# A shorter root chain in two group norms, a first tile made by three engines, and warming products spread over the statistics

**Profiler page.** The page is one execution under the profiler, slowest core; times in us unless marked ns, Lnnn a source line. Parts: engine busy times, 40 slices in busy tenths (PEclk is TensorE's granted clock), DMA queues, the critical chain, the costliest instruction groups (busy, mean ns, idle before and its releaser), DMA issues.

```text
span 129.3 us, 4788 instructions; the slowest of 8 cores (128.2 to 129.3 us)
## 1 busy us (share of the span) xinstructions
PE 119.2 (92%) x2039; PEld 81.2 (63%) x1868; DVE 95.6 (74%) x407; ACT 90.4 (70%) x169; POOL 44.7 (35%) x81
## 2 busy tenths in 40 slices
PE   2948998999999999997989999999999999999991
PEld 1423553766858676794447777777777777777760
DVE  5878769296998989888785767666676767666662
ACT  4007787899999677996069787795969779595500
POOL 6922948505833033884042113130121313022200
PEclk9998699999999999999999999999999999999997
DMA  4999502210111111100000000001010100101101
GB/s 117 181 301 332 177 10 56 71 51 25 46 41 42 50 31 45 51 5 5 0 0 3 5 0 15 32 5 42 5 42 8 41 3 5 42 5 42 47 0 42
DMA packets 5545, 6.53 MB, mean 50 GB/s; under 512 B 1138, under 2 KB 3892, under 8 KB 5524
## 3 DMA queue, kind: packets, MB, share of 16 engines
q1 hardware_dynamic: 5332, 6.04, 16.2%
q0 software_dynamic: 192, 0.20, 0.6%
HBM read 3.57 MB, written 1.08 MB: 36 GB/s over the span
## 4 chain that ended last, share of the span: by engine, by line
PE 76%; DMA 7%; DVE 6%; POOL 3%; ACT 2%; issue 2%; SPq 2%; DVEq 0%; POOLq 0%; ACTq 0%
PE ps_qk L1029 9%; PE ps_t L1256 7%; PE ps_s L1256 7%; PE ps_v L986 5%; DMA xo<-x_rows 5%; PE ps_o L1256 4%; PE ps_qk L1256 4%; PE ps_x L1256 4%; PE ps_v L1256 4%; PE ps_t L1096 3%; PE ps_o L986 3%; DMA qq<-qkl 2%; PE ps_t L1085 2%; PE ps_s L1203 2%; POOL pl L424 2%
## 5 line engine op out<-in xcount | busy, mean ns | idle before, releaser
L387 POOL TENSOR_TENSOR qkl<-qk,qq 128x512 f16<-128x512 f32 x8 | 9.4, 1171 | 19.2 <-ACT qk L526 11.2
L1289 PEld LDWEIGHTS <-wsh 128*128 128x128 f16 x127 | 12.2, 96 | 0.0
L1281 PEld LDWEIGHTS <-wsh 128*128 128x128 f16 x127 | 12.1, 96 | 0.0
L863 DVE TENSOR_REDUCE nmax<-ps_s 128x8 bf16<-128x1024 f32 x8 | 9.7, 1218 | 2.9 <-PE ps_s L1057 2.9
L447 POOL TENSOR_TENSOR xrl<-xr,xrh 128x128 f16<-128x128 f32 x7 | 2.9, 420 | 24.1 <-ACT xr L595 24.1
L999 PE MATMUL ps_s<-blank 128*128 128x512 f16 x28 | 8.7, 471 | 2.3 <-DVE blank L716 2.3
L595 ACT ACTIVATE xlh<-xo,affine 64x128 f16<-64x128 f32 x15 | 9.1, 604 | 1.4 <-DVE affine L711 1.1
L540 ACT ACTIVATE gst<-gst,eps 128x1 f32<-128x1 f32 x2 | 0.6, 294 | 12.5 <-DVE gst L687 12.5
L595 ACT ACTIVATE xl<-xo,affine 64x128 f32<-64x128 f32 x14 | 8.4, 601 | 0.2
L625 ACT ACTIVATE res<-xo,wtb 64x128 f32<-64x128 f32 x16 | 8.2, 514 | 0.3
L525 ACT ACTIVATE kk<-ps_qk,bqk,scales 128x512 f16<-128x512 f32 x7 | 5.5, 781 | 4.2 <-PE ps_qk L1029 3.5
(11 more groups left out here) (339 smaller groups left out, 517.5 us busy)
## 6 DMA issues: line engine op xcount, KB each, us to landing
raw<-x_taps SPq DMA_DIRECT2D x8, 256.0 KB, 7.8
out<-og SPq DMA_DIRECT2D x8, 132.0 KB, 1.8
xo<-x_rows SPq DMA_DIRECT2D x3, 256.0 KB, 2.9
kk<-kk SPq DMA_DIRECT2D x16, 32.0 KB, 1.9
qq<-qkl SPq DMA_DIRECT2D x16, 32.0 KB, 1.9
kl<-qkl SPq DMA_DIRECT2D x10, 32.0 KB, 1.9
wtb<-w_conv SPq DMA_DIRECT2D x1, 289.0 KB, 6.0
xo<-x_rows SPq DMA_DIRECT2D x2, 128.0 KB, 5.5
```

Of the source, the lines that this page charges most:

```text
L387: nc.gpsimd.tensor_tensor(qkl[s][:], qk[s % 2][:], qq[s][:], ALU.subtract).then_inc(qkl_done, 1)
L863: nc.vector.tensor_reduce(nmax[s][:], ps_s[:], AX_X, ALU.max, negate=True).then_inc(max_done, 1)
L1281: nc.tensor.ldweights(wsh[:, 0, :])
L1289: nc.tensor.ldweights(wsh[:, 0, :])
```

**Timings so far.**

| | before |
|---|---|
| time, median of 3 runs | 130.76 us (130.57 to 130.87) |
| the profiled execution: its time | 131.16 us |
| its span, slowest core (core 0) | 129.3 us |
| spans of the 8 cores | 128.2 to 129.3 us |
| core 1: span | 128.5 us |
| granted TensorE clock, core 0, 11.7 to 13.7 us | 0.53 of full |
| granted TensorE clock, core 0, 13.7 to 16.5 us | 0.73 |
| granted TensorE clock, core 1, 9.5 to 16.5 us | 1.00 |
| busy over the span, core 0: TensorE, VectorE, ScalarE, GpSimd | 92%, 74%, 70%, 35% |

**Computes.**

```python
def _gn(v, G=32, eps=1e-05):          # C = 32: one channel a group
    g = v.reshape(B_, H_, W_, G, C_ // G)
    return ((g - mean(g)) / sqrt(var(g) + eps)).reshape(v.shape)

def reference(x, Wq, bq, Wk, bk, Wv, bv, w, b):      # x: (8, 64, 128, 32) f32
    x = x + conv_attention(_gn(x), ...)   # q, k, v: 3x3 convs, dilation 2; softmax along W in each row
    x = x + column_scan(_gn(x), w, b)     # 128 steps: g = relu(conv_5(xcol + h) + b)
    return x
```

**Patch.** In both norms the product of the Newton step with the root (`step`) is gone: the root goes into `over` instead, and one instruction joins the two. The first half of the first tile's high part is made by VectorE, the second by ScalarE, and the f32 tile by GpSimd, in two halves. The weights' inverse comes behind VectorE's half tile. The cast of the identity goes from VectorE to ScalarE, ahead of the first root. The zeros for the warming products are written first, and the products run as 13, 5, 2, 5 and 5, the second and third run behind the second and fourth piece of the statistics; each run loads its weights once.

```diff
-WARM = (19, 4, 5)
+WARM = (13, 5, 2, 5, 5)
...
 GpSimd
-            nc.gpsimd.tensor_scalar(xh[0][:, TP // 2:TP, inner_cols], raw[:, 0, TP // 2:TP], sc1[:], bi1[:], ...).then_inc(hi0_rest, 1)
+            nc.gpsimd.tensor_scalar(xn[:, 0, 0:half], raw[:, 0, 0:half], sc1[:], bi1f[:], ALU.mult, ALU.add).then_inc(xn0_ok, 1)
+            nc.gpsimd.tensor_scalar(xn[:, 0, half:TP], raw[:, 0, half:TP], sc1[:], bi1[:], ALU.mult, ALU.add).then_inc(xn0_ok, 1)
             pool.wait_ge(raw_in[1], 16)
             nc.gpsimd.tensor_scalar(xn[:, 1], raw[:, 1], sc1[:], bi1[:], ALU.mult, ALU.add).then_inc(xn1_ok, 1)
             scale_qk()
...
 ScalarE
             nc.scalar.activation(preload[:, 0:1], eps[:], ACT.Sqrt)
+            act.wait_ge(ident_ok, 1)
+            nc.scalar.activation(identb[:], ident[:], ACT.Copy).then_inc(identb_ok, 1)
             root(0)
             nc.scalar.activation(preload[:, 1:2], eps[:], ACT.Exp)
             act.wait_ge(gn1_ok, 1)
             act.wait_ge(consts, 1)
-            normalise(0, 0, 0)
+            act.wait_ge(raw_in[0], 16)
+            nc.scalar.activation(xh[0][:, TP // 2:TP, DIL:DIL + W], raw[:, 0, TP // 2:TP], ACT.Identity, bias=bi1[:],
+                                 scale=sc1[:]).then_inc(hi0_rest, 1)
             hi(1, 1)
...
 VectorE, gathered(which)
-                dve.wait_ge(inverse_ok, which + 1)
-                nc.vector.tensor_scalar(over[which][:], base[which][:], inverse, None, ALU.mult).then_inc(over_ok, 1)
 VectorE, corrected(which, done)
-                root, inverse, square, step = (gst[:, i:i + 1] for i in range(3, 7))
+                root, inverse, square = (gst[:, i:i + 1] for i in range(3, 6))
+                dve.wait_ge(inverse_ok, which + 1)
                 dve.wait_ge(std_ok, which + 1)
-                link(nc.vector.tensor_scalar(square, root, root, inverse, ALU.mult, ALU.mult))
-                link(nc.vector.tensor_scalar(step, square, 3.0, root, ALU.subtract, ALU.mult))
+                nc.vector.tensor_scalar(square, root, root, inverse, ALU.mult, ALU.mult).then_inc(square_ok, 1)
+                dve.wait_ge(base_ok, 3 + which)
+                nc.vector.tensor_scalar(over[which][:], base[which][:], inverse, root, ALU.mult, ALU.mult).then_inc(over_ok, 1)
+                dve.wait_ge(square_ok, which + 1)
                 dve.wait_ge(over_ok, which + 1)
-                nc.vector.tensor_scalar(affine[which][:], over[which][:], step, None, ALU.mult).then_inc(done, 1)
+                nc.vector.scalar_tensor_tensor(affine[which][:], square.to_broadcast(over[which].shape), 3.0, over[which][:],
+                                               ALU.subtract, ALU.mult).then_inc(done, 1)
 
+            nc.vector.memset(blank[:], 0.0).then_inc(blank_ok, 1)
             nc.vector.memset(eps[:], EPS).then_inc(eps_ok, 1)
...
             scales1()            # now ends with wm[:, 2:4] = max(ps_o, 1e-30), "weights_top"
-            weight_scales()
+            nc.vector.tensor_scalar(xh[0][:, 0:TP // 2, DIL:DIL + W], raw[:, 0, 0:TP // 2], sc1[:], bi1f[:], ALU.mult,
+                                    ALU.add).then_inc(hi0_first, 1)
+            weights_inverse()    # wm[:, 4:6] = 1 / wm[:, 2:4]
...
             split_weights(for_v, 2)
-            nc.vector.tensor_copy(identb[:], ident[:]).then_inc(identb_ok, 1)
             lo(2, 2)
...
 TensorE
             def keep_warm(count, bank=0):
+                nc.tensor.ldweights(blank[:, 0:P])
                 for _ in range(count):
-                    nc.tensor.matmul(to, blank[:, 0:P], blank[:], start=True, stop=True)
+                    with_loaded(to, blank[:, 0:P], blank[:], True)
...
-            pe.wait_ge(xl_zero, 5)
+            pe.wait_ge(blank_ok, 1)
             keep_warm(WARM[0])
+            pe.wait_ge(bn1, 2)
+            keep_warm(WARM[1])
+            pe.wait_ge(bn1, 4)
+            keep_warm(WARM[2])
             pe.wait_ge(consts, 1)
             gather(0)
-            keep_warm(WARM[1])
+            keep_warm(WARM[3])
             pe.wait_ge(ones_ok, 1)
             pe.wait_ge(wmax_part, 2)
             nc.tensor.matmul(ps_o[:, 0:2], ones[:], wm[:, 0:2], start=True, stop=True).then_inc(wmax_all, 1)
-            keep_warm(WARM[2])
+            keep_warm(WARM[4])
             pe.wait_ge(wh_ok, 1)
             conv_qk(0, 0)
```

More of the change, by code:

```diff
@@ L152, in build @@
         first = sb("first", [P, 2])
-        gst = sb("gst", [P, 7])
+        gst = sb("gst", [P, 6])
         gr_hi = sb("gr_hi", [P, 2, COLS + 2], F16)
@@ L231, in build @@
         w_in = sem("w_in"); wl_in = sem("wl_in");
-        zeroed = sem("zeroed"); consts = sem("consts"); sel0 = sem("sel0"); eps_ok = sem("eps_ok"); xl_zero = sem("xl_zero");
+        zeroed = sem("zeroed"); consts = sem("consts"); sel0 = sem("sel0"); eps_ok = sem("eps_ok"); xl_zero = sem("xl_zero"); blank_ok = sem("blank_ok");
         identb_ok = sem("identb_ok")
         ident_ok = sem("ident_ok"); ones_ok = sem("ones_ok")
-        wmax_part = sem("wmax_part"); wmax_all = sem("wmax_all"); wmax_inv = sem("wmax_inv"); scale_chain = sem("scale_chain"); unscale_ok = sem("unscale_ok")
+        wmax_part = sem("wmax_part"); wmax_all = sem("wmax_all"); wmax_top = sem("wmax_top"); wmax_inv = sem("wmax_inv"); scale_chain = sem("scale_chain"); unscale_ok = sem("unscale_ok")
         wh_ok = sem("wh_ok"); split_ok = sem("split_ok")
         chain = sem("chain"); bn1 = sem("bn1")
-        gn_in = sem("gn_in"); gn_rows = sem("gn_rows"); std_ok = sem("std_ok"); agg_ok = sem("agg_ok"); own_ok = sem("own_ok"); base_ok = sem("base_ok"); eps_added = sem("eps_added"); inverse_ok = sem("inverse_ok"); over_ok = sem("over_ok"); inner_ok = sem("inner_ok"); gn1_ok = sem("gn1_ok"); gn2_ok = sem("gn2_ok")
-        xn_done = sem("xn_done"); xn1_ok = sem("xn1_ok"); hi0_rest = sem("hi0_rest"); hi_done = sem("hi_done"); lo_done = sem("lo_done")
+        gn_in = sem("gn_in"); gn_rows = sem("gn_rows"); std_ok = sem("std_ok"); agg_ok = sem("agg_ok"); own_ok = sem("own_ok"); base_ok = sem("base_ok"); eps_added = sem("eps_added"); inverse_ok = sem("inverse_ok"); square_ok = sem("square_ok"); over_ok = sem("over_ok"); inner_ok = sem("inner_ok"); gn1_ok = sem("gn1_ok"); gn2_ok = sem("gn2_ok")
+        xn_done = sem("xn_done"); xn0_ok = sem("xn0_ok"); xn1_ok = sem("xn1_ok"); hi0_first = sem("hi0_first"); hi0_rest = sem("hi0_rest"); hi_done = sem("hi_done"); lo_done = sem("lo_done")
         qk_mm = sem("qk_mm"); v_mm = sem("v_mm"); kk_done = sem("kk_done"); qk_done = sem("qk_done"); factors = sem("factors"); qk_factors = sem("qk_factors"); qkl_done = sem("qkl_done"); qk_scales = sem("qk_scales")
@@ L370, in scale_qk @@
                 nc.gpsimd.tensor_scalar(unscale_v[:], top, 1.0 / (W_TOP * X_SCALE * V_SCALE), None, ALU.mult).then_inc(unscale_ok, 1)
-            inner_cols = slice(DIL, DIL + W)
             pool.wait_ge(consts, 1)
@@ L375, in _ @@
             pool.wait_ge(gn1_ok, 1)
-            nc.gpsimd.tensor_scalar(xh[0][:, TP // 2:TP, inner_cols], raw[:, 0, TP // 2:TP], sc1[:], bi1[:], ALU.mult,
-                                    ALU.add).then_inc(hi0_rest, 1)
+            half = TP // 2
+            nc.gpsimd.tensor_scalar(xn[:, 0, 0:half], raw[:, 0, 0:half], sc1[:], bi1f[:], ALU.mult, ALU.add).then_inc(xn0_ok, 1)
+            nc.gpsimd.tensor_scalar(xn[:, 0, half:TP], raw[:, 0, half:TP], sc1[:], bi1[:], ALU.mult, ALU.add).then_inc(xn0_ok, 1)
             pool.wait_ge(raw_in[1], 16)
@@ L488, in normalise @@
                 act.wait_ge(raw_in[g], 16)
[L489 to L493, removed]
+                act.wait_ge(lo_done, g - 1)
+                if g < NG - 1:
+                    nc.scalar.activation(xn[:, s % 2], raw[:, g], ACT.Identity, bias=bi1[:], scale=sc1[:]).then_inc(xn_done, 1)
                 else:
                     half = TP // 2
[L496 to L501, removed]
+                    nc.scalar.activation(xn[:, s % 2, 0:half], raw[:, g, 0:half], ACT.Identity, bias=bi1[:], scale=sc1[:])
+                    nc.scalar.activation(xn[:, s % 2, half:TP], raw[:, g, half:TP], ACT.Identity, bias=bi1l[:],
                                          scale=sc1[:]).then_inc(xn_done, 1)
@@ L510, in hi @@
                     return
-                act.wait_ge(xn_done, g)
+                act.wait_ge(xn_done, g - 1)
                 if not isinstance(g, int) or g >= 4:
@@ L688, in gathered @@
                 dve.wait_ge(agg_ok, which + 1)
-                inverse = gst[:, 4:5]
                 nc.vector.tensor_scalar(gst[:, 2:3], gst[:, 1:2], EPS, None, ALU.add).then_inc(eps_added, 1)
@@ L695, in gathered, with corrected @@
                 dve.wait_ge(eps_added, which + 1)
-                nc.vector.reciprocal(inverse, gst[:, 2:3]).then_inc(inverse_ok, 1)
+                nc.vector.reciprocal(gst[:, 4:5], gst[:, 2:3]).then_inc(inverse_ok, 1)
                 if which == 0:
                     weights_max()
-                dve.wait_ge(base_ok, 3 + which)
```

(57 more changed lines are left out.)

**Predicted.** Two stretches were taken to move the end: the first norm with the start of the convolutions, and the second norm. Gains of 0.25 + 0.2 = 0.45 us gave 130.3 us, range 129.7 to 130.9.

**Outcome.** The kernel now needs 1.0% more time.

The change made the kernel slower: the ratio to the kernel before is 1.0100, with a 95% interval of 1.0069 to 1.0131. The medians of 7 runs each are 132.73 us after (131.35 to 133.0) and 130.96 us before (130.57 to 131.33). The profiled execution took 132.8 us with a span of 130.8 us on its slowest core.

The account below looks back on a forecast made before the run.

Parts of the forecast that it names:

- Second norm: Between attention and recurrence: step product dropped, over product hidden in the square's shadow; 0.25 us less on every core.
- First norm on an undisturbed core: Before the convolutions: the same 0.25 us saved, but weights come at the same time and bound the first convolution; gain about zero.
- First norm on the slowest core: Seven products in or ahead of TensorE's idle gap mostly remove the clock drop: about 0.5 us there, 0.2 us counted.
- The first shifted scores wait for a DMA, so I count nothing for it.: First norm: the identity cast leaves VectorE (1.19 us on core 0), but no gain is counted, as these scores await a DMA.
- The way to the other side: First warming run cut to 13 products leaves a gap near 5 to 6.7 us; weights 0.6 us later, 131.1 us; slower: 0.13.

**Why the prediction was wrong.**

It forecast 130.3 us and a small gain; the kernel became 1.0% slower, with a median of 132.73 us. The forecast added up gains in the two norms and put everything between them at nothing; the loss arose between them.

**The main cause.** Loading the warming products' weights once a run takes 21 instructions out of TensorE's stream (28 loads and 28 products before, 5 and 30 after). TensorE's instructions arrive in packets of 16 KB, each of which takes one of the 16 DMA engines about 0.9 to 1.6 us (1.8 at most). With fewer instructions ahead, the first such packet came at 20.0 us in place of 19.0 (core 1), later into a DMA, the move of the first group's low parts (qq<-qkl), for which the first shifted scores (ps_t<-qq,kk) wait: that move landed at 22.6 us in place of 21.9, TensorE idled 2.1 us in place of 1.0, and on four of eight cores the granted clock then stood at 0.5 for a little over 3 us, which costs a core 1.5 us. With the loads put back, and all else of the change kept, the kernel took 130.25 us, ratio 0.9943 to the kernel before. With one load a run put alone into the kernel before it took 133.49 us, ratio 1.0159. That it is the number of instructions and not the loads was shown by cutting each warming product in four with the few loads kept: the packet moved to 15.2 us, the first shifted scores of core 1 to 20.6 us from 22.7, and the best cores to 126.9 us.

That the packet is TensorE's follows from these runs, as only the number of TensorE's instructions changed and the packet moved with it. That the move waits for the end of the packet is borne out by all cores of the profiled executions. In the five kernels in which the two met (before, changed, loads put back, one load a run alone, wait filled), the move landed 2.4 to 4.0 us after its issue and 0.9 to 1.9 us after the packet's end, on all 40 cores. In the kernel with quarter products, where the packet was over before, it landed after 1.9 us on all eight. That part of the move stands in the queue of the same engine is inferred: the views do not name the engine of a packet, but on core 1 of the changed kernel no other packet started in the last 0.6 us of the instruction packet.

"Runtime: NRT & Kernel Launch" of the Trainium skill, section "Instruction fetch mechanics", says that a sequencer fetches its instructions in blocks of 16 KiB through a DMA queue of its own while it executes, at a cost that is mostly hidden. The trace agrees on the size (one packet, 0.02 MB); the cost to another transfer was not hidden here.

**Second norm, forecast 0.25 us of gain from the step product.** 0.17 us were measured, and mostly by another way. The product of `over` was taken to vanish in the shadow of the square; it now depends on the root, starts 0.19 us behind the square and takes 0.28 us, and the last instruction waits for it. So from the square to the first column tile only 0.04 us is gained (0.89 to 0.85 us). The other 0.14 us lies ahead of the square, which starts 0.40 us after the root in place of 0.54, since `over` no longer comes before it; the prediction did not name that.

**First norm on an undisturbed core, forecast zero.** This term was too small. The weights did come at nearly the same time (0.16 us later on core 1), but the wait of 0.46 us between them and their low part disappeared once the work was shared out differently, and ScalarE's first copy of a convolution's result (kk<-ps_qk) started 0.36 us earlier. What removed that wait was not tried. The gain was real, and did not reach the end until the loads were put back: then the first shifted scores of core 1 started at 21.63 us in place of 21.96. That the time of that kernel, 130.25 us, is so near to the forecast is luck, as its terms were others.

**First norm on the slowest core, forecast 0.2 us.** The drop of the clock at 11.8 us is gone, as forecast, and no core of the profiled execution drops there. On core 0 the same first copy of ScalarE starts at 15.27 us in place of 16.55. At the end nothing of it is left: behind the wait for the move its shifted scores start at 22.9 us, where they started at 22.8.

**"The first shifted scores wait for a DMA, so I count nothing for it."** This is the step that failed. It put the wait of the first shifted scores at no change, as if that DMA came a fixed time after its issue, and it gave the 21 instructions that the change takes out no term at all. Before the change the DMA landed on core 1 some 3.1 us after its issue, where moves of the same size have a median of 1.9 us, and nobody asked what the other 1.2 us were. The same packet was already in the way then, from 0.1 us after the issue; the change had it come 1.4 us after the issue, and the move landed after 3.9 us.

**The way to the other side**, a core that drops its clock between the shorter first run of warming products and the next (131.1 us), was named in kind but in the wrong place and too small: it looked for idle time made by the warming products themselves, not for idle time 10 us behind them. With nine warming products put into the new wait the start of the shifted scores stayed at 22.7 us (core 1), no clock fell there, and the time was 131.38 us, ratio 1.0007. So the late start costs what the gains elsewhere bring, about 0.6% (0.9943 to 1.0007), and the drop adds the other 0.9%, which is nearly all of the 1.0% against the kernel before.

"TensorE: Matmul & The Clock Gate" of the Trainium skill, section "HAM oscillation — how this bites in real kernels", describes TensorE's clock falling after a wait for a DMA. That is what four cores show here, after 1.6 to 2.2 us of idle time; the other four waited 1.6 to 2.1 us and kept their clock, so the length of the wait alone does not tell which core drops.

**What to carry to other kernels.**

When a change alters the number of instructions of an engine, ask where its instruction packets now fall, and look in the DMA queues for the line of the instruction queue next to every short transfer that the critical path waits for. A transfer that lands far later than its own median is a warning: something else may hold an engine, and moving either of the two moves the time, for good or ill. Take out one part of a change at a time before giving it up: here one line hid a gain of 0.6%.

**What the runs showed of the hardware.**

- A 16 KB instruction packet takes one of 16 DMA engines about 0.9 to 1.6 us, in two cases 1.8. The first group's move of 32 KB, where it met the packet, landed 2.4 to 4.0 us after its issue; the median of such moves is 1.8 to 1.9 us.
- Work ahead of a point and the clock behind it are tied over long distances: 21 instructions fewer before 12 us cost 1.5 us on some cores after 23 us.
- One shift of the packets moves all that follow. With 90 instructions more the first conflict was gone, and another arose at 52 us, where the last group's move landed after 3.0 us in place of 1.8.
